# A DLRM tower with three CIN layers: other places for the G products, the turns and ScalarE's groups, and one step of a unit's split on GpSimd

**Profiler page.** The page is one execution under the profiler, slowest core; times in us unless marked ns, Lnnn a source line. Parts: engine busy times, 40 slices in busy tenths (PEclk is TensorE's granted clock), DMA queues, the critical chain, the costliest instruction groups (busy, mean ns, idle before and its releaser), DMA issues.

```text
span 729.8 us, 11257 instructions
## 1 busy us (share of the span) xinstructions
PE 666.9 (91%) x3093; PEld 504.1 (69%) x3093; DVE 574.4 (79%) x1727; ACT 498.5 (68%) x1476; POOL 517.3 (71%) x485
## 2 busy tenths in 40 slices
PE   3766999989998999999998999999999999999998
PEld 2445677666776787767776787767777787776865
DVE  2627889978899848998999848998998948888820
ACT  2636677767867748777867748777868648787622
POOL 6775888987888748887888748887856526566630
PEclk9877999999999999999999999999999999999999
DMA  7220000000000000000000000000000200000000
GB/s 247 78 75 4 4 4 3 4 3 4 4 4 2 3 2 4 3 4 3 2 4 3 3 3 4 3 4 3 3 2 0 94 2 1 0 1 2 1 1 0
DMA packets 8776, 10.72 MB, mean 15 GB/s; under 512 B 3792, under 2 KB 7504, under 8 KB 8457
## 3 DMA queue, kind: packets, MB, share of 16 engines
q1 hardware_dynamic: 3593, 8.68, 3.5%
q0 software_dynamic: 5120, 1.32, 2.0%
HBM read 9.99 MB, written 0.00 MB: 14 GB/s over the span
## 4 chain that ended last, share of the span: by engine, by line
PE 58%; POOL 21%; DVE 9%; issue 7%; ACT 5%; DMA 0%; POOLq 0%; SPq 0%; DVEq 0%; ACTq 0%
PE bank L724 13%; PE bank L726 12%; PE bank L725 12%; POOL feat L346 11%; POOL sum_a L355 7%; DVE sum_d L613 6%; PE bank L747 5%; PE bank L739 4%; ACT products L451 4%; PE bank L692 2%; PE bank L699 2%; PE bank L700 2%; POOL sum_half L355 2%; PE bank L706 2%; DVE z_low L581 1%
## 5 line engine op out<-in xcount | busy, mean ns | idle before, releaser
L613 DVE SCALAR_TENSOR_TENSOR sum_d<-bank,x0T,sum_d 128x128 f32<-128x128 f32 x1280 | 347.0, 339 | 22.1 <-PE bank L726 20.7
L451 ACT ACTIVATE products<-bank,x0T 128x128 f32<-128x128 f32 x768 | 222.4, 385 | 145.9 <-PE bank L726 143.7
L724 PE MATMUL bank<-w_high,x_high 128*128 128x512 f32 (+1 forms) x640 | 279.7, 437 | 22.0 <-DVE sum_d L613 19.2
L725 PE MATMUL bank<-w_low,x_high 128*128 128x512 f32 (+1 forms) x640 | 249.4, 390 | 0.0
L726 PE MATMUL bank<-w_high,x_low 128*128 128x512 f32 (+1 forms) x640 | 249.3, 390 | 0.0
L346 POOL DMA_INDIRECT feat<-in_tables,idx x160 | 172.8, 1080 | 34.7 <-issue 20.7
L355 POOL TENSOR_TENSOR sum_a<-products 128x512 f32<-128x512 f32 x64 | 86.4, 1350 | 105.8 <-ACT products L451 105.6
L724 PEld LDWEIGHTS bank<-w_high,x_high 128*128 128x128 f32 x640 | 122.4, 191 | 52.1 <-DVE sum_d L613 16.7
L725 PEld LDWEIGHTS bank<-w_low,x_high 128*128 128x128 f32 x640 | 122.2, 191 | 24.8 <-issue 0.2
L726 PEld LDWEIGHTS bank<-w_high,x_low 128*128 128x128 f32 x640 | 121.5, 190 | 25.3
L613 DVE SCALAR_TENSOR_TENSOR sum_d<-bank,x0T,first_products 128x128 f32<-128x128 f32 x256 | 72.0, 342 | 59.4 <-ACT first_products L451 32.6
(11 more groups left out here) (67 smaller groups left out, 550.2 us busy)
## 6 DMA issues: line engine op xcount, KB each, us to landing
feat<-in_tables,idx POOLq DMA_INDIRECT x160, 2.4
G<-in_w SPq DMA_DIRECT2D x1, 2496.0 KB, 9.4
w_sb<-in_w SPq DMA_DIRECT2D x1, 2496.0 KB, 9.9
feat<-in_wt SPq DMA_DIRECT2D x1, 768.0 KB, 4.6
feat<-in_wt SPq DMA_DIRECT2D x1, 512.0 KB, 6.0
G<-in_w0a SPq DMA_DIRECT2D x1, 448.0 KB, 3.4
G<-in_w0b SPq DMA_DIRECT2D x1, 448.0 KB, 4.1
G<-in_selections SPq DMA_DIRECT2D x1, 438.3 KB, 5.1
```

The source lines that it names most:

```text
L451: last = nc.scalar.activation(dst[:, at + i * HID:at + (i + 1) * HID], src[:, i * HID:(i + 1) * HID], ACT.Copy, scale=x0_column(t, c, j))
L613: nc.vector.scalar_tensor_tensor(sum_d[:, n % 2, at], src[:, at], x0_column(t, c, j), so_far, ALU.mult, ALU.add).then_inc(d_done, 1)
L724: mm(dst, x1_high[:, t % 2, at], w1_high[:, cols], start=True, stop=False)
L725: mm(dst, x1_high[:, t % 2, at], w1_low[:, cols], start=False, stop=False)
```

**Timings so far.**

| what | before |
|---|---|
| median of 3 runs | 730.33 us (729.03 to 731.37) |
| profiled execution, its own time | 731.59 us |
| its span | 729.8 us |
| granted TensorE clock, mean | 0.979 |
| PE busy (share of the span) | 666.9 us (91%) |
| PE weight loads busy | 504.1 us (69%) |
| DVE busy | 574.4 us (79%) |
| POOL busy | 517.3 us (71%) |
| ACT busy | 498.5 us (68%) |

**Task.**

```python
e = jnp.stack([tbl_f[ids[:, f]] for f in range(39)], axis=1)      # 512 x 39 x 16
Xi, res = e, []
for W, b in ((W0, b0), (W1, b1), (W2, b2)):                       # 128 x (39 * fields of Xi)
    Wr = W.reshape(128, 39, Xi.shape[1])
    Xi = jnp.einsum('hjk,bjd,bkd->bhd', Wr, e, Xi) + b[None, :, None]
    res.append(Xi.sum(axis=2))
h = jnp.concatenate([*res, dense_ctx], axis=1)
h = jnp.maximum(h @ W_top1 + b_top1, 0.0)
h = jnp.maximum(h @ W_top2 + b_top2, 0.0)
y = h @ W_top3
```

**Patch.**

- ScalarE's third group in a chunk is group 5, not 6, and VectorE takes 6 in place of 5.
- The G product of the chunk before stands ahead of group 9, not 8, and so does ScalarE's copy of it.
- In an even tile the two turns of a unit stand at slots 26 and 33, not 22 and 31; the x0 turn stays at slot 36, so that it now follows them by three slots and has three between it and the G product.
- The unit's rest (spread minus high part) is subtracted by GpSimd, behind the first sum of the tile's first chunk, not by VectorE at slot 6. The middle part moves from slot 9 to 17, the low part (VectorE) from slot 12 to 20. The units 0 and 1 at the start are split as before.

```diff
-GROUPS = "ADDADDADAD"
+GROUPS = "ADDADADDAD"
...
-G_AT = 8
+G_AT = 9
...
-SPLIT_AT = [0, 3, 6, 9, 12]
-TURN_AT = [22, 31]
+SPLIT_AT = [0, 3, 17, 20]
+TURN_AT = [26, 33]
...
+            def take_rest(u):
+                pool.wait_ge(high_ready, u + 1)
+                pool.wait_ge(spread_ready, u + 1)
+                pool.wait_ge(mid_ready, u)
+                pool.wait_ge(low_ready, u)
+                pool.tensor_tensor(rest, spread, split[:, :, 0, :], ALU.subtract).then_inc(rest_ready, 1)
...
                 add(sum_a[:], product(n, 0), product(n, 1))
+                if n % CHUNKS == 0 and unit_at(n // CHUNKS) is not None:
+                    take_rest(unit_at(n // CHUNKS))
                 for _ in range(GATHERS_PER_CHUNK[n] - 1):
...
-                    if split_step(t, s) == 3:
+                    if split_step(t, s) == 2:
                         middle(unit_at(t))
...
             def spread_lanes(u):
                 dve.wait_ge(gathered[u], gathers_of(u) * DMA_INC)
                 wait(dve, high_ready, u)
+                wait(dve, rest_ready, u)
...
-                    if split_step(t, s) == 2:
-                        take_rest(unit_at(t))
-                    if split_step(t, s) == 4:
+                    if split_step(t, s) == 3:
                         low(unit_at(t))
```

**Effect.** Change in run time: -4.6%.

The changed kernel takes 696.78 us (median of 3 runs, 696.46 to 697.46) against 730.33 us before: the ratio is 0.9543, 95% interval 0.9516 to 0.9570, so 33.5 us less. Its profiled execution has a span of 695.0 us (before: 729.8) at a mean granted TensorE clock of 0.980 (before: 0.979). The clock is a small part of the difference at most: in the tiles, the trace before has one stretch at half clock (granted 0.50, the 1.2 GHz level), from 153.7 to 157.1 us, at the end of a pause of 1.80 us for sum_d; the trace after has none there. Half of its 3.4 us, 1.7 us, is the most that it can have cost (an estimate).

The account below looks back on a forecast made before the run. TensorE, in order and nearly always busy, was taken to bound the kernel between the start and the tower; 18 us of waits removed, some 7 us returning, left about 11 us: 730.3 - 11 = 719 us, range 712 to 728.

Parts of the forecast that it names:

- The three waits at the shared bank go, about 18 us.: TensorE's waits at the G product for x0T and x2T, and at the turns for G's copy, vanish almost whole: 18 us.
- about 1.2 us of work in the group that now comes ahead of the G product: Three matmuls ahead of the G product give about 1.2 us, against waits of at most 0.8 (x0T) and 1.2 us (x2T).
- Some 7 us of them come back as waits for VectorE's sums.: TensorE, no longer pausing, meets VectorE's bank releases, so some 7 of the 18 us return as waits for sum_d.
- VectorE is busy for 36.0 of 38 us in an odd tile: In an odd tile's stretch VectorE is busy 36.0 of 38 us and loses no work, so not all 18 us come through.
- VectorE loses 8 us of subtractions.: Seven or so subtractions of 1.1 us each leave VectorE for GpSimd, about 8 us.
- turns getting more distance: The turns in TensorE's order get more distance from the copies of bank_m; their wait was 2.9 us.
- GpSimd has room for it.: GpSimd takes the subtractions at an estimated 1.6 us each, within its idle time for ScalarE's products, so off the path.

**Why the prediction was wrong.**

The prediction was 719 us (712 to 728), and 696.8 came out: right in direction, but a third of the size.

**The main cause of the outcome.** TensorE sets the time of the tiles, and what was won is its standing time: from 62.9 to 35.4 us over the span, and its busy time from 666.9 to 659.6 us for the same matmuls. Two things made it stand. The larger is the G product, issued too early for what it reads: moved by one group and nothing else changed, the kernel fell from 730.1 to 714.6 us; moved back in the changed kernel, the time rose from 696.8 to 711.4. The other is VectorE's load in the first third of each even tile: with the G product and the order of the groups changed, but the unit's split and turns as before, the kernel took 708.3 us, and TensorE still waited 9.4 us for VectorE's sums and 3.5 us for its z_low (the low part of the first layer). The order of the groups adds to the first, since it makes x2T earlier: put back alone it costs 8.2 us (705.0), and the G product's weights come late 25 times instead of 9. The G product and the order together, with nothing else changed, gave 730.1 to 708.3 us, 21.8 of the 33.5. Taken back singly the three parts cost 14.6 + 11.5 + 8.2 = 34.3 us, near the 33.5 of all together: they hardly overlap.

**"The three waits at the shared bank go, about 18 us."** Right in size. In the tiles they were 10.6 us for x0T, 4.8 for x2T and 2.9 for the turns, 18.3 us together; 0.6 us are left. The reason given, about 1.2 us of work in the group that now comes ahead of the G product, does not carry it alone: the figure adds the lengths of three matmul records that overlap; after the change the three start 0.23 us apart, and a group takes 0.69 us (321.99 to 322.68 us). The G product's move alone left 2.1 us of waiting for x2T, one wait of 1.3 us; ScalarE's earlier group was needed too. The turns' wait went with the G product's move, before the turns were moved.

**"Some 7 us of them come back as waits for VectorE's sums."** This is the step that failed. They fell instead, from 10.3 to 2.0 us. The reason given was that VectorE is busy for 36.0 of 38 us in an odd tile; after the change it is busy for 37.06 of 38 us in an odd tile, and TensorE is busy there for 37.82. A busy share of 95% was taken for a limit, though VectorE had held TensorE up in the even tiles above all: 8.5 of the 10.3 us were six waits for sum_d of 1.2 to 1.8 us, each behind a low part. Even the G product's move alone, which takes no work from VectorE, lowered the waits for sums to 5.8 us and brought 3.4 us for z_low in their place: nothing came back. With the order of the groups changed too and the split as it was, the waits for VectorE were 13.2 us against 10.5 before: some 2.7 us came back, not 7, and the new split removed them with the rest.

**"VectorE loses 8 us of subtractions."** The size of the work was about right (seven subtractions fewer, 6.0 us less busy time), its worth was left out of the sum. It was not the 8 us that counted but where the work stood. With the subtraction left on VectorE and only the middle and low parts and the turns late, the kernel took 699.7 us; with the subtraction on GpSimd but the low part at its old slot, 701.3. The first keeps a pause of 0.87 us for z_low, the second one of up to 1.64 us for a bank behind the low part; only both changes together remove both. In the second, three even tiles have such a pause above 1 us, each behind a VectorE subtraction that ran stretched beside a GpSimd sum (1.97 to 2.32 us instead of 0.71 to 0.81), and two even tiles without a stretched one have none. So the early work and the stretch go together there; that the stretch is a cause is read from the rows, no run takes it away alone. The prediction read the diff's moved slots as turns getting more distance, and gave the low part's move from slot 12 to 20 no price at all.

**"GpSimd has room for it."** Right: 1.42 us each, and the G product waits 0.6 us for x2T.

**What the sum also lacked:** the side cost of a pause. A pause counts as its idle time in the list of waits, but the matmuls around it lose their overlap too; TensorE's busy time fell by 7.3 us with not one matmul fewer. From 80 us to the end of the groups, TensorE's row of matmuls stands 44 times before and 20 times after. One pause measured below cost 0.28 us beyond its idle time; 24 fewer at that price are 6.7 us, an estimate, and up to 1.7 us is the stretch at half clock. The other kernels go the same way: with the G product alone moved 47 pauses stay, many of them short, and the busy time stays at 666.2 us; with the order of the groups changed too 20 stay, and it is 662.9. The 22 us between forecast and outcome are mostly these two terms: 7 expected at VectorE against 8 less, some 15 us, and 7 us of busy time.

**What to carry to other kernels.**

On an engine that works in program order and sets the time, a product that needs another engine's result belongs as late in the order as its reader allows: one group of distance was worth 15.6 us here, with no work removed (more than one was not tried). Where a second engine is 95% busy, look for the single stretch in which its work is bunched, or takes longer than elsewhere, and spread that, before concluding from the share that it will take back what the first engine gains. And price a pause of TensorE above its recorded idle time.

**What the runs showed of the hardware.**

**A pause costs more than it records.** In the kernel with the old split TensorE idled 0.85 us ahead of the matmul at 304.92. In a full stream a 512-column matmul of this kind starts 0.23 us after the one ahead, though each record is 0.40 us long; from the matmul at 303.67 the second next would have started at 304.13, and it started at 305.26: 1.13 us lost for 0.85 recorded. The Trainium skill, "TensorE: Matmul & The Clock Gate", section "Step-by-step: what each phase is for", says that the drain of one matmul overlaps the fill of the next; this trace agrees, with 0.40 us records 0.23 us apart.

**VectorE's subtractions between SBUF tiles stretch when GpSimd's sums run beside them.** A z_low of 512 elements takes 0.71 us in one place and 2.14 us in another of the same tile. The long one runs from 297.32 to 299.46 in the kernel with the subtraction back on VectorE:

```profile
292.79 0.71 DVE L581 TENSOR_TENSOR z_low<-z,z_high 128x512 fp32r<-128x512 f32 x1
...
297.32 2.14 DVE L581 TENSOR_TENSOR z_low<-z,z_high 128x512 fp32r<-128x512 f32 x1
```

and GpSimd's rows of that stretch:

```profile
296.63 0.96 POOL L346 DMA_INDIRECT feat<-in_tables,idx  x1
297.60 1.30 POOL L355 TENSOR_TENSOR sum_a<-sum_a,products 128x512 f32<-128x512 f32 x1
```

It ends 0.56 us after GpSimd's sum does, a little less than its own time undisturbed, as if it had been held until then. In all eight traces, each of the 244 z_low with no GpSimd sum beside it took 0.67 to 0.74 us, gathers beside it or not; of the others the longest took 2.36 us. VectorE's sums out of PSUM show no such thing: none took over 0.354 us, with a GpSimd sum beside it or without. The Trainium skill, "SBUF — State Buffer", section "Who interferes with whom", says that a VectorE instruction with two SBUF inputs contends with a GpSimd instruction that reads SBUF, and one with at most one SBUF input, outside the modes that use two ports, does not; these rows agree. No run here turns GpSimd's sums off, so the cause is read from the rows and not shown by an experiment. For this kernel it means that where VectorE's subtractions fall against GpSimd's sums helps to decide whether TensorE stands: the 0.87 us pause for z_low is shorter than the 1.43 us by which that z_low was stretched, and with the low part early and the subtraction on GpSimd the two longest pauses, of 1.64 us, stand behind low parts of 2.31 and 2.32 us instead of 0.81.
